# Values by token halves, an expert load in their midst, and a modulation row moved into the second norm

**Trace summary.** The page is one execution under the profiler, slowest core; times in us unless marked ns, Lnnn a source line. Parts: engine busy times, 40 slices in busy tenths (PEclk is TensorE's granted clock), DMA queues, the critical chain, the costliest instruction groups (busy, mean ns, idle before and its releaser), DMA issues.

```text
span 1062.8 us, 16635 instructions; the slowest of 8 cores (1049.4 to 1062.8 us)
## 1 busy us (share of the span) xinstructions
PE 869.1 (82%) x5168; PEld 424.6 (40%) x5264; DVE 442.8 (42%) x763; ACT 471.2 (44%) x998; POOL 218.8 (21%) x182
## 2 busy tenths in 40 slices
PE   3535478898999898899767845798999998999994
PEld 0112244455544443444335413443444443444441
DVE  1458877931214633433676434632222222222221
ACT  3112124442344544556422324264665665665562
POOL 0200000000000000000000201233555555455552
PEclk9767789999999999999888876799999999999997
DMA  9899722366483299654899792456998989898888
GB/s 268 183 233 216 150 93 88 113 110 91 78 136 64 28 213 229 213 179 160 181 233 237 187 267 44 78 98 125 188 161 157 169 158 185 165 167 159 155 166 129
DMA packets 58697, 166.14 MB, mean 156 GB/s; under 512 B 7660, under 2 KB 7660, under 8 KB 58616
## 3 DMA queue, kind: packets, MB, share of 16 engines
q0 software_dynamic: 35536, 95.01, 53.2%
q1 hardware_dynamic: 23080, 70.06, 20.3%
HBM read 131.06 MB, written 67.64 MB: 187 GB/s over the span
## 4 chain that ended last, share of the span: by engine, by line
DMA 42%; PE 31%; issue 11%; DVE 9%; ACT 3%; SPq 2%; POOL 1%; DVEq 0%; POOLq 0%; ACTq 0%; another core or an unknown queue 0%
DMA out<-ysb,idx 26%; DMA xo<-x 8%; PE psC L514 5%; PE psA L579 3%; DMA out<-xo 3%; PE psA L596 3%; PE psB L596 2%; DMA WM<-wmod 2%; PE psA L447 2%; DVE lnst L937 2%; PE psB L579 2%; DMA xb<-x 2%; DVE lnst L843 2%; PE psA L692 2%; SPq L1460 1%
## 5 line engine op out<-in xcount | busy, mean ns | idle before, releaser
L1365 POOL DMA_INDIRECT out<-ysb,idx x78 | 123.2, 1579 | 227.9 <-DMA out<-ysb,idx 127.0
L1330 ACT ACTIVATE hgT<-psC,shift,scale 128x128 bf16<-128x128 bf16 x312 | 113.3, 469 | 89.1 <-PE psC L672 89.1
L692 PE MATMUL psA<-EXP,hgT 128*128 x622 | 147.1, 391 | 4.6 <-issue 4.3
L1330 ACT ACTIVATE hgT<-psT,shift,scale 128x128 bf16<-128x128 bf16 x312 | 113.3, 468 | 82.3 <-PE psT L672 82.3
L692 PE MATMUL psB<-EXP,hgT 128*128 x586 | 136.4, 385 | 3.4 <-issue 1.5
L1127 DVE SCALAR_TENSOR_TENSOR ysb<-psA,wsl,gb 128x1024 f32<-128x1024 f32 x39 | 50.0, 1283 | 140.8 <-PE psA L697 133.0
L1127 DVE SCALAR_TENSOR_TENSOR ysb<-psB,wsl,gb 128x1024 f32<-128x1024 f32 x39 | 50.1, 1284 | 134.0 <-PE psB L697 120.7
L692 PEld LDWEIGHTS psA<-EXP,hgT 128*128 128x128 bf16 x624 | 61.4, 101 | 74.1 <-issue 13.2
L692 PEld LDWEIGHTS psB<-EXP,hgT 128*128 128x128 bf16 x624 | 60.5, 99 | 68.3 <-issue 5.7
L1351 POOL DMA_INDIRECT hg<-h2scr,idx x78 | 77.3, 991 | 23.8 <-issue 22.2
L1337 POOL DMA_DIRECT2D EXP<-expw x8 | 7.0, 884 | 294.7 <-remote 144.7
(11 more groups left out here) (228 smaller groups left out, 1277.3 us busy)
## 6 DMA issues: line engine op xcount, KB each, us to landing
xb<-x SPq DMA_DIRECT2D x32, 512.0 KB, 4.7
xo<-x SPq DMA_DIRECT2D x32, 512.0 KB, 6.9
EXP<-expw POOLq DMA_DIRECT2D x8, 2048.0 KB, 38.1
out<-xo SPq DMA_DIRECT2D x32, 512.0 KB, 9.0
WM<-wmod SPq DMA_DIRECT2D x16, 512.0 KB, 18.7
h2scr<-h2b SPq DMA_DIRECT2D x32, 256.0 KB, 8.7
WMB<-wmod POOLq DMA_DIRECT2D x2, 2048.0 KB, 30.9
WM<-wmod POOLq DMA_DIRECT2D x2, 2048.0 KB, 24.5
```

The lines of the kernel that those rows point to most:

```text
L692: t.matmul(halves(y)[h], hgT[i % 3][:, k, :], pieces[w][0], start=(k == 0), stop=False)
L1330: m = s.activation(hgT[i % 3][:, k, :], psH[i % 2][:, 128 * k:128 * k + 128], AF.Identity, bias=shift[:, k, n:n + 1], scale=scale[:, k, n: ...
L1365: g.indirect_dma_start(dout[n], bass.IndirectOffsetOnAxis(idx[n][:, j:j + 1], 0), ysb[i % NYS], None, compute_op=ALU.add).then_inc(d_y[n], 16)
```

**Old kernel.**

| | us |
|---|---|
| median of 3 runs | 1061.77 (1060.54 to 1063.81) |
| the profiled execution's own time | 1064.41 |
| its span on the slowest core (all: 1049.4 to 1062.8) | 1062.8 |
| TensorE busy | 869.1 (82%) |
| VectorE busy | 442.8 (42%) |
| ScalarE busy | 471.2 (44%) |
| GpSimd busy | 218.8 (21%) |

**Reference program.**

```python
mod = (silu(c) @ wmod).reshape(16, 6, 1, -1)
sa, ca, ga, sb, cb, gb = (mod[:, j] for j in range(6))
ga = (2 * (ga >= 0) - 1) * maximum(abs(ga), 0.25)      # gb likewise
h = layernorm(x) * (1 + ca) + sa
# attention is over heads: energy[n] is 16 x 16, summed over all tokens
energy = einsum('nahd,nbhd->nab', q, k)
out = einsum('nab,nbsd->nasd', softmax(energy / 8), v)
x = x + ga * (out.reshape(N, S, HID) @ Wo + bo)
h = layernorm(x) * (1 + cb) + sb
x = x + gb * (sum over the 2 chosen experts of (h @ expert_W[e] + expert_b[e]) * comb[e]) / 2
```

**Modification.** Four things change. The first sequence's values go by token halves: all eight chunks of WVP for the first 1024 tokens, then all eight for the rest, and H1T is two tensors for each sequence, one for each half (the second sequence keeps its order). The load of expert 4, whose slot is that of the first half, is issued when eight of these values are done; experts 5 and 3 stay where they were. Row 2 goes into the second sequence's norm, in two halves that share one bank of psC, after tiles 9 and 11 on TensorE and after tiles 12 and 14 of this sequence on VectorE; its weight is loaded once the first sequence's first Gram part is done, and row 3's weight after both halves. Row 5 goes ahead of the first values.

```diff
--- before.py
+++ after.py
@@ -57,8 +57,13 @@
 XON = [i // NXO + 1 for i in range(NU)]
 
 
-ROW2_AT = 9
+VALUES = [[(v % 8, v // 8) for v in range(NT)], [divmod(v, 2) for v in range(NT)]]
+ROW2_AT = (9, 11)
 
 GA, GE = 4, 9
 
@@ -118,7 +123,8 @@
     WVT = at("WVT", [128, NCHUNK, HID], BF16, 2 * W16)
     WVP = [at("WVP0", [128, NCHUNK, HID], BF16, 3 * W16),
            at("WVP1", [128, NCHUNK, HID], BF16, W16)]
-    H1T = [at(f"H1T{n}", [128, NCHUNK, SEQ], BF16, (4 + 2 * n) * W16) for n in range(N_SEQ)]
+    H1T = [[at(f"H1T{n}{h}", [128, NCHUNK, SEQ // 2], BF16, (4 + 2 * n + h) * W16)
+            for h in range(2)] for n in range(N_SEQ)]
 
     WM = at("WM", [128, 2, NCHUNK, HID], F32, 4 * W16)
     WMB = [at("WMB0", [128, NCHUNK, HID], BF16, 3 * W16),
@@ -304,6 +310,7 @@
 
     t_md = sem("t_md")
     t_row = sem("t_row")
+    t_row2 = sem("t_row2")
     t_gm = sem("t_gm")
     t_T = sem("t_T")
     t_ga = sem("t_ga")
@@ -381,22 +388,30 @@
             for k in range(NCHUNK):
                 part(1, 1, k, psA)
 
+        def mod_row2(h):
+
+            if h == 0:
+                t.wait_ge(d_wmj, 16)
+            t.wait_ge(s_t, ROW2_AT[h] + 1)
+            for k in range(NCHUNK):
+                m = t.matmul(psC[0:N_SEQ, 512:1024], csil[:, k, :],
+                             WMB[0][:, k, 512 * h:512 * h + 512],
+                             start=(k == 0), stop=(k == NCHUNK - 1))
+            m.then_inc(t_row2, 1)
+
         def mod_row(j):
             if j < 4:
                 t.wait_ge(d_wmj, 16 * (j - 1))
             else:
                 t.wait_ge(d_wm4[j - 4], 16)
-            if j == 2:
-                ps = (psC[0:N_SEQ, 512:1024], psG[0:N_SEQ, :])
-                t.wait_ge(v_rep, 2)
-            else:
-                ps = halves(psC[0:N_SEQ, :])
-                if j == 3:
-                    t.wait_ge(s_g, 2 * GE)
-                elif j == 4:
-                    t.wait_ge(s_t, 4 * NCHUNK)
-                else:
-                    t.wait_ge(v_mid, 2 * MID)
+            ps = halves(psC[0:N_SEQ, :])
+            if j == 3:
+                t.wait_ge(s_g, 2 * GE)
+            elif j == 4:
+                t.wait_ge(s_t, 4 * NCHUNK)
+            else:
+                t.wait_ge(v_row, 3)
+                t.wait_ge(v_gm, 4)
             W = WMB[0] if j < 4 else WM4[j - 4]
             if j in (3, 4):
 
@@ -465,9 +480,7 @@
 
             us = range(4 * c, 4 * c + 4)
             if c == 0:
-                if n == 0:
-                    t.wait_ge(v_row, 1)
-                else:
+                if n:
                     t.wait_ge(s_t, 2 * NCHUNK)
                     t.wait_ge(v_mid, 1)
             for u in us:
@@ -506,6 +519,8 @@
                     t.wait_ge(v_row, 2)
             elif n == 0:
                 t.wait_ge(s_t, w)
+                if w - 1 in ROW2_AT:
+                    t.wait_ge(v_rs, ROW2_AT.index(w - 1) + 1)
             elif w >= 2:
                 t.wait_ge(s_t, x - 1)
             if i < NCHUNK - 1 and h == 0:
@@ -532,8 +547,7 @@
                 t.wait_ge(s_T, NU)
             else:
 
-                t.wait_ge(v_row, 3)
-                t.wait_ge(v_gm, 4)
+                t.wait_ge(v_row, 4)
             t.wait_ge(v_mid, MID * n + 1)
             t.matmul(psM[n][0:16, 0:128], cst[:, C_SEL:C_DIAG], esb[:],
                      start=True, stop=True).then_inc(t_sel, 1)
@@ -551,8 +565,6 @@
                 if n == 0:
                     t.wait_ge(d_wvt, 16)
                     t.wait_ge(s_g, GE + 3)
-                else:
-                    t.wait_ge(v_row, 4)
             else:
                 t.wait_ge(v_fd, 8 * n + k)
             for g in range(8):
@@ -561,7 +573,7 @@
             m.then_inc(t_fd, 1)
 
         def values(n, v):
-            c, h = divmod(v, 2)
+            c, h = VALUES[n][v]
             ps = psAB[v % 2] if n == 0 else psC
             if v == 0:
                 t.wait_ge(v_fd, 8 * (n + 1))
@@ -577,14 +589,14 @@
             for k in range(NCHUNK):
                 for q in range(2):
                     m = t.matmul(halves(ps)[q], WVP[n][:, k, 128 * c:128 * c + 128],
-                                 H1T[n][:, k, 1024 * h + 512 * q:1024 * h + 512 * q + 512],
+                                 H1T[n][h][:, k, 512 * q:512 * q + 512],
                                  start=(k == 0), stop=(k == NCHUNK - 1))
             m.then_inc(t_v, 1)
 
         def output(i):
             n, a = divmod(i, NT)
             ps = psAB[i % 2]
-            t.wait_ge(s_v, NT * n + 2 * (a // 2) + 2)
+            t.wait_ge(s_v, NT if n == 0 else NT + 2 * (a // 2) + 2)
             if a == 0:
                 t.wait_ge(v_ga, 9 * (n + 1))
             if i < 2:
@@ -703,8 +715,6 @@
         for i in range(NT):
             turn(i)
             gram_first(i)
-            if i == ROW2_AT:
-                mod_row(2)
         for c in range(4):
             gram_rest(0, c)
         for w in range(NT):
@@ -715,6 +725,8 @@
             if w:
                 energy(0, w - 1)
             gram_first(NT + w)
+            if w in ROW2_AT:
+                mod_row2(ROW2_AT.index(w))
         energy(0, NT - 1)
         for c in range(4):
             gram_rest(1, c)
@@ -733,14 +745,13 @@
         energy(1, NT - 1)
         mod_row(4)
         gate_shift()
+        mod_row(5)
         for v in range(NT):
             values(0, v)
             if v == 1:
                 mid_sel(1)
             if v == 3:
                 mid_att(1)
-            if v == 4:
-                mod_row(5)
             if 5 <= v < 13:
                 fold(1, v - 5)
         for a in range(NU + 3):
@@ -791,13 +802,12 @@
 
         def mod_row(j):
             ps = psC[0:N_SEQ, :]
-            v.wait_ge(t_row, j - 1)
             if j == 2:
-                for h, p in enumerate((psC[0:N_SEQ, 512:1024], psG[0:N_SEQ, :])):
-                    v.tensor_copy(halves(mrow[0])[h], p).then_inc(v_rs, 1)
                 v.wait_ge(v_rs, 2)
                 ps = mrow[0]
-            elif j == 5:
+            else:
+                v.wait_ge(t_row, j - 2)
+            if j == 5:
                 v.wait_ge(d_modw, 16)
             cols = psC[:, 0:16].rearrange("p (k n) -> p k n", n=N_SEQ)
             if j == 3:
@@ -819,6 +829,10 @@
                 v.wait_ge(v_rs, b + 3)
                 v.scalar_tensor_tensor(mrowb, mrow[1], 2.0, mrow[0],
                                        ALU.mult, ALU.mult).then_inc(v_row, 1)
+
+        def row2_half(h):
+            v.wait_ge(t_row2, h + 1)
+            v.tensor_copy(halves(mrow[0])[h], psC[0:N_SEQ, 512:1024]).then_inc(v_rs, 1)
 
         def gates():
 
@@ -1141,8 +1155,10 @@
             if i:
                 ln_stats(i)
             ln_norm(i)
-            if i == ROW2_AT + 1:
-                mod_row(2)
+            for h in range(2):
+                if i == min(NT + ROW2_AT[h] + 3, NU - 1):
+                    row2_half(h)
+        mod_row(2)
         energies(0)
         block_diagonal(0)
         mod_row(3)
@@ -1203,7 +1219,7 @@
         def turned(i):
             n, u = divmod(i, NT)
             s.wait_ge(t_T, i + 1)
-            s.activation(H1T[n][:, :, 128 * u:128 * u + 128],
+            s.activation(H1T[n][u // 8][:, :, 128 * (u % 8):128 * (u % 8) + 128],
                          psT.rearrange("p (k t) -> p k t", k=NCHUNK), AF.Copy).then_inc(s_T, 1)
 
         def gram_out(outs):
@@ -1372,15 +1388,15 @@
 
         g.wait_ge(d_wm[1][5], 16)
         g.dma_start(WK, wview(dwk)).then_inc(d_wk, 16)
-        g.wait_ge(t_md, 2)
-        mod_row(2, WMB[0], d_wmj)
         g.wait_ge(t_md, 4)
         g.dma_start(WQ, wview(dwq)).then_inc(d_wq, 16)
         g.dma_start(trib, dtri).then_inc(d_cst2, 16)
         g.dma_start(gatew, wview(dgw)).then_inc(d_cst2, 16)
         g.dma_start(borow, dbo).then_inc(d_cst2, 16)
         g.dma_start(gbrep, dgbr).then_inc(d_cst2, 16)
-        g.wait_ge(t_row, 1)
+        g.wait_ge(t_ga, 1)
+        mod_row(2, WMB[0], d_wmj)
+        g.wait_ge(t_row2, 2)
         mod_row(3, WMB[0], d_wmj)
         g.wait_ge(v_ln, LN * NU)
         g.dma_start(WVT, wview(dwvt)).then_inc(d_wvt, 16)
@@ -1390,8 +1406,9 @@
         g.wait_ge(t_t, 4 * NCHUNK)
         g.dma_start(WO, wview(dwo)).then_inc(d_wo, 16)
         load_expert(0)
+        g.wait_ge(t_v, NT // 2)
+        load_expert(4)
         g.wait_ge(t_v, NT)
-        load_expert(4)
         load_expert(5)
         load_expert(3)
         g.wait_ge(t_v, NU)
@@ -1468,8 +1485,7 @@
                 for n in range(N_SEQ):
                     y.dma_start(dout[n][0:TRASH, :], zero).then_inc(d_z, 16)
                     y.dma_start(h2scr[n][0:TRASH, :], zerob).then_inc(d_z, 16)
-            if i == NT + 2:
-                row_out(2)
+        row_out(2)
         for i in range(2):
             out_load(i)
         y.wait_ge(d_modw, 16)
```

**Forecast.** VectorE was taken to bound the first norm, TensorE the second, and crowded DMA the outputs' start. Terms -9.5 + 3.6 - 0.8 - 3.0 = -9.7 us gave 1052 us, range 1045 to 1058.

**Outcome.** The kernel now needs 0.78% less time.

| | before | changed |
|---|---|---|
| median of 20 runs each, us | 1063.16 | 1056.65 |
| lowest, us | 1060.30 | 1051.96 |
| profiled execution: span of its slowest core, us | 1062.8 | 1050.7 |
| median span of its eight cores, us | 1056.0 | 1047.3 |

The ratio is 0.9922, 95% interval 0.9906 to 0.9938: 8.3 us faster on 1061.77.

The account below looks back on a forecast made before the run.

Parts of the forecast that it names:

- The first norm gives 9.5 us: First sequence's norm, paced by VectorE: moving the third row out removes its wait and work from the path, 9.5 us.
- The 10 us in which VectorE waits for an x tile near 70 us: First norm, before the tile at 78.54: 10 us idle stays, as another weight load fills the DMA engines there.
- The row costs 3.6 us in the second norm: Second sequence's norm, limited by TensorE: the third row's 16 products add 3.6 us; VectorE copies each half in time.
- The later loads fit in: The later row load shares the DMA with WVT and two more rows; shares 0.70 and 0.64 leave it room.
- The named way to a slower kernel: Moved load delays WVT and later rows; TensorE waits 15 us between 255 and 300; end 1067 us; slower chance 0.04.
- The sixth row ahead of the values saves 0.8 us: Before the fold at 324.79: 1.5 us of TensorE waiting passed, about 0.7 us waiting for gate weights added; -0.8 us.
- The expert load in the values' midst gives 3 us: Outputs' start: 6.3 us lost to DMA crowding; one load moved to idle DMA at half of the values regains 3 us.
- Whatever follows only starts earlier: Outputs and experts after the changed stretches: they only start earlier, with no further term in the sum.

Follow-up runs that it names:

- The five variants: Five follow-up kernels: only the third row moved (ratio 0.9932); the change without that row; expert 4's load put back; third row's weight loaded early; 13 idle products added.

**Why the prediction was right, and where its terms were off.**

The forecast was 1052 us, 9.7 us faster; the kernel became 8.3 us faster (ratio 0.9922, interval 0.9906 to 0.9938). The main cause of the gain is the modulation's third row leaving the first norm: this took 76.7 us in place of 86.0. With this row moved alone the kernel ran at ratio 0.9932 (0.9899 to 0.9964), nearly the whole of it. The two intervals overlap, so the kernels' times do not show that the rest of the change adds anything; what it adds is read from the stretches of the traces.

**The first norm gives 9.5 us: right.** VectorE sets the pace there, and it stood in line for TensorE's product and then spent its own time on the row: 13.96 us from one tile to the next in place of 4.42. The first norm went from 86.0 to 76.7 us, 9.3 less. That this comes from VectorE's program and not from the DMA was shown by loading the row's weight at its old time in the changed kernel: the norm still took 76.2 us. The 10 us in which VectorE waits for an x tile near 70 us were left standing in the forecast, and they stayed: its tile landed at 78.0 us in the changed kernel and at 78.4 before.

**The row costs 3.6 us in the second norm: right.** TensorE is the limit there. The stretch grew from 95.1 to 98.9 us, as its 16 products last twice 1.89 us. VectorE's copy of the first half was done 1.4 us before the bank was used again.

**The later loads fit in: right.** The moved weights of the third and fourth rows share the DMA with WVT and the last two rows' weights. They filled the engines (share 1.02 from 212 to 242 us), but the sixth row's weight landed 20 us before its use. The named way to a slower kernel, 15 us of TensorE waiting for these loads, did not come.

**The sixth row ahead of the values saves 0.8 us: wrong, the stretch around it grew by 1.1 us.** This is the step that failed. The forecast set 1.5 us of waiting before the second sequence's fold against 0.7 us of a new wait. The wait before the fold did go (1.5 us), and the new wait for the gate biases was 0.64 us. But the sum counted every product at full clock and took the clock's drops as fixed. From the fifth row to the first output tile the kernel needs 75.3 us where it needed 74.2, since the first output tile now runs at half clock for 3.4 us, 5.30 us in place of 3.61. With 13 unused products put into TensorE's 3.0 us of waiting ahead of it, the tile took 3.61 us and the stretch 73.4 us, 0.8 us less than before; that this is the very size of the forecast's term is in part luck, as the two numbers come from two traces, taken on different occasions. The Trainium skill, "TensorE: Matmul & The Clock Gate", Part 1, says that the throttled clock is the default and that activity releases it; the filled wait agrees. With the third row moved alone the same wait of 2.9 to 3.0 us dropped the clock on two cores of eight only, so one such wait does not always do it. A second loss of 1.2 us of the same kind lies behind the fourth row: seven of eight cores were at half clock there for some 6.8 us (granted clock 0.5, that is 1.2 GHz), all eight of the kernel before for 3.4. It was not in the forecast. The five variants show it on one to three cores of eight, and why was not settled.

**The expert load in the values' midst gives 3 us: right.** Output tiles 0 to 9 took 66.1 us in place of 70.0, 3.9 less. With only this load put back they took 68.4 us, and the waits for x reached up to tile 7 again. Among kernels traced on one chip the early load was worth 3.1 us, twice: 65.3 against 68.4, and 65.6 against 68.7. The load ran in a stretch where the DMA had been idle (share 0.00, now 0.39). The Trainium skill, "DMA: Bandwidth & Descriptors", in the section on queues, rings and completion order, says that each engine serves its queues by turns, packet by packet; no row here shows the turns themselves. What the rows show is that an x load of 512 KB took 14.5 us in the kernel before while the expert loads ran, and about 4 us in the changed kernel once they had landed. Three cores of the changed kernel made the nine tiles in 65.3 us, one of them with TensorE busy all 47 us of 381 to 428, so no more waiting for x is left to be taken out there.

**Whatever follows only starts earlier: right within what these runs can tell.** At output tile 9 the changed kernel is 7.1 us ahead (432.8 against 439.9), which is the sum of the measured terms, -9.3 + 3.8 + 1.2 + 1.1 - 3.9 = -7.1. One more microsecond appears in the outputs, one in the experts; the cores of one trace differ by up to 7 us there.

Taken together: the predicted terms -9.5, +3.6, -0.8 and -3.0 came out as -9.3, +3.8, +1.1 and -3.9, and +1.2 us was not foreseen. That the total came so near rests in part on luck: the load gained 0.9 us more than forecast, which made up for a part of what TensorE's clock took.

**What to carry to other kernels.**

Work that two engines hand to each other does not belong in a stretch where the receiving engine is the limit, even if it is small: 5.4 us of VectorE's work on the row cost 9.5 us there, with the wait for TensorE, and the row cost 3.8 us in a stretch where the sending engine is the limit and the receiver has slack. A load whose buffer comes free by parts can start early if the work that frees it is reordered; price it by the wait that it lifts from the transfers beside it, here 3.1 to 3.9 us for a 2 MB load. When a sum shifts waits of TensorE about by single microseconds, carry for each wait of some 3 us ahead of a dense stretch the possible price of a slow start, here 1.7 us.

**What the runs showed of the hardware.**

TensorE waits 2.9 to 3.0 us before the first output tile of the changed kernel, and on all eight cores this tile then runs at half clock for 3.4 us (5.1 to 5.3 us in place of 3.61). In the kernel before, where the wait was 2.64 us, this is so on one core of eight. The length of the wait does not settle it: with the third row moved alone the wait was 2.9 to 3.0 us too, and two cores of eight dropped. With 13 products of no use put into the wait none of the four cores measured dropped, and the stretch was 1.9 us shorter. A wait that costs 3 us in the profile thus costs up to 1.7 us more in the rows behind it, where no wait is shown.
